# Gated cross-attention with a mixture of experts on eight cores: one front array, 46 zero products, new engine orders

## The chip, the cores and the metric

The kernel runs on all eight cores of one Trainium2 chip (cores 0 to 3 and 4 to 7 are its two dies). Each core takes 4 of the 32 batches and exchanges nothing with the others. The metric is the device time in microseconds (us) of the slowest core. Each core has five engines with an instruction list each: PE (TensorE, matrix products, with PEld for its weight loads), DVE (VectorE), ACT (ScalarE), POOL (GpSimd) and SP (SyncE, which here issues the transfers). A semaphore is a counter by which one list waits for another.

## What is computed

A block with two gated residual steps: cross-attention of 256 rows of x on 77 rows of context, then a feed-forward layer with one shared part (256 wide) and 8 experts (128 wide each), of which every row uses the best two.

```python
qh = (layernorm(x) @ Wq + bq)    # (32, 256, 256), 16 heads of 16
kh = ctx @ Wk + bk               # ctx (32, 77, 128)
vh = ctx @ Wv + bv
attn = softmax(qh @ kh.T / 4)
x = x + tanh(g_xattn) * ((attn @ vh) @ Wo + bo)
h = layernorm(x)
shared = (silu(h @ shared_gate) * (h @ shared_up)) @ shared_down
coef = top2_of(softmax(h @ router))          # zero for the other six
routed = sum_e coef[e] * ((silu(h @ gate[e]) * (h @ up[e])) @ down[e])
x = x + tanh(g_ffn) * (routed + shared)
```

## The kernel before

The code is written engine by engine. Each engine has small helper functions that first wait for semaphores and then issue a few instructions; below them stands one long hand-written list of calls, which alone sets the order of that engine. `scores(b, s)` is step s (0 to 7) of the scores of batch b, `gate_up(b, m)` and `down(b, m)` are chunk m (0 to 9) of the feed-forward layer of batch b (0 and 1 are the shared part, 2 to 9 the experts).

**Transfers.** SP issues, in this order, x of batch 0 (L232), `consts` (L249: identity, key mask, biases and gains, 75 KB), `cT` (L250: the transposed context of all four batches, 154 KB), `wk` (L251, 256 KB), `wv` (L252, 128 KB), `wq` (L253, 256 KB), the bias of the output projection (L254), x of batch 1, `wo`, the router weights, and the feed-forward weights in six pieces of 640 KB. Each has its own semaphore.

**Start of PE.** `keep_warm(42)` (L328) multiplies a tile of zeros by itself 42 times. `keys(g)` (L344), four of them, needs `cT` and `wk` and makes the keys of four heads for all batches. `turn_x(0)` (L320) transposes the normalised rows `xh` with the identity of `consts`; it needs ACT's `norm(0)` (L551), which is released by POOL's `inv_std1(0)` (L916 to L921). `values(h)` (L354), two of them, needs `wv`; `queries(0)` (L336) needs `wq` and the transposed rows; then come the scores (L365).

**Further on.** After a score step, DVE takes maxima (L737), ACT the exponentials (L585); PE transposes the probabilities (`turn_p`, L384), multiplies by the values (`attend`, L397), transposes back (`turn_o`, L406) and projects (`out_proj`, L416). The feed-forward layer is `gate_up` (L466), tanh on ACT (L623; for chunks 3, 6 and 9 the three steps L625 to L628 instead), the gate on DVE (L830) or POOL (L959), the hidden row on DVE (L838), its split into a rounded part (ACT, L638) and the rest (POOL `hidden_lo`, L972), and `down` (L490). Products of the feed-forward layer use each weight twice, as a rounded part and what is left: ACT rounds each of the six pieces (`weights_hi`, L648), and the rest is a subtraction, `weights_lo(0)` on DVE (L858), `weights_lo(1)` to `weights_lo(5)` on POOL (L977). `gate_up(0, 5)` is the first that needs the piece of `weights_lo(4)`, `down(0, 5)` the first that needs `weights_lo(5)`. Router weights go from `route` (L442, L444) through DVE to `turn_coefs` (L474).

Of the kernel before, what the change touches and what calls it, by code (L numbers as in the profile page):

```python
# [74 lines left out]
def build(nc, x, ctx_in, consts_in, bo_in, wq_in, wk_in, wv_in, wo_in, wr_in, wg_in, wu_in, wd_in, out):  # L75
    with ExitStack() as ctx:
        def sb(name, shape, dt=F32):
            return ctx.enter_context(nc.sbuf_tensor(name, shape, dt))
# [218 lines left out]
        def _(pe):  # L297
# [205 lines left out]
            scores(1, 5); turn_p(1, 0, 1); turn_p(1, 0, 2); attend(1, 0); turn_x2(0); scores(1, 6); scores(1, 7)
            turn_p(1, 1, 0); gate_up(0, 0); gate_up(0, 1); turn_p(1, 1, 1); turn_p(1, 1, 2); route(0)
            gate_up(0, 2); attend(1, 1); turn_coefs(0); down(0, 0); turn_x(2); gate_up(0, 3); queries(2)
            turn_o(1); gate_up(0, 4); scores(2, 0); scores(2, 1); out_proj(1); scores(2, 2); down(0, 1)
            gate_up(0, 5); scores(2, 3); scores(2, 4); turn_p(2, 0, 0); gate_up(0, 6); down(0, 2); turn_p(2, 0, 1)
            scores(2, 5); turn_p(2, 0, 2); down(0, 3); gate_up(0, 7); down(0, 4); turn_x2(1); gate_up(0, 8)
            gate_up(0, 9); route(1); scores(2, 6); down(0, 5); scores(2, 7); down(0, 6); attend(2, 0)
            turn_coefs(1); down(0, 7); turn_p(2, 1, 0); turn_x(3); gate_up(1, 0); queries(3); turn_p(2, 1, 1)  # L510
            down(0, 8); turn_p(2, 1, 2); gate_up(1, 1); scores(3, 0); scores(3, 1); down(0, 9); gate_up(1, 2)
            scores(3, 2); gate_up(1, 3); attend(2, 1); gate_up(1, 4); turn_o(2); down(1, 0); gate_up(1, 5)
            scores(3, 3); turn_p(3, 0, 0); down(1, 1); out_proj(2); scores(3, 4); scores(3, 5); down(1, 2)
            turn_p(3, 0, 1); turn_p(3, 0, 2); gate_up(1, 6); down(1, 3); scores(3, 6); gate_up(1, 7); scores(3, 7)
            turn_x2(2); turn_p(3, 1, 0); down(1, 4); down(1, 5); attend(3, 0); gate_up(1, 8); route(2)
            turn_p(3, 1, 1); turn_p(3, 1, 2); down(1, 6); gate_up(1, 9); gate_up(2, 0); attend(3, 1)
# [531 lines left out]
```

## Time and profile before

| | us |
|---|---|
| median of 3 runs | 177.41 (177.01 to 191.09) |
| the profiled execution | 177.6 |
| its span, slowest core (core 3) | 175.6 |
| its span, fastest core (core 1) | 172.0 |
| PE busy on the slowest core | 163.1 (93%) |
| DVE, ACT, POOL busy on it | 97.0, 99.9, 110.8 |

The span is the time from the first to the last instruction of a core; the profiled execution's own time is 2.0 us more than its longest span. A timeline row gives the start of a group of like instructions, how long it lasts, the engine, the line, the tile written and read, and in brackets how long the engine stood idle before it and what ended that. Because products are pipelined, a group's duration reaches a little into the next group: the step from one start to the next is what a group costs on the path. PEclk is the granted TensorE clock as a share of full speed; the two levels are 2.4 and 1.2 GHz.

### The profile page before, as it was taken

The numbers are of one execution on the slowest core, as the hardware profiler recorded it, in microseconds if no ns is written. First come the engines' busy times: TensorE is split into PE (matmuls) and PEld (weight loads), VectorE is DVE, ScalarE is ACT, GpSimd is POOL, SyncE is SP. The second block draws the span as 40 slices with busy tenths as digits, with TensorE's granted clock in tenths as the row PEclk, the third lists the DMA queues.
The fourth block names the chain that finished last, engine by engine and source line by source line (L and its number), as shares of the span: only waits on it lengthen the run. The fifth ranks groups of instructions, "written<-read, shape, count | busy, mean of one in ns | idle before, by whom it ended". The sixth has DMA issues, their size and how long they took to land.

```text
span 175.6 us, 3693 instructions; the slowest of 8 cores (172.0 to 175.6 us)
## 1 busy us (share of the span) xinstructions
PE 163.1 (93%) x1238; PEld 153.6 (87%) x1238; DVE 97.0 (55%) x298; ACT 99.9 (57%) x298; POOL 110.8 (63%) x142
## 2 busy tenths in 40 slices
PE   7598788877999999999999999999999999999993
PEld 7466478756898998999999999999999999999993
DVE  2044868958559288258458527266646462364342
ACT  2235999998936397686565674943317425333440
POOL 8528254999994239997760984343617857688550
PEclk9999999999999999999999999999999999999999
DMA  5996117800000240000250100000061100710001
GB/s 91 252 296 232 40 33 231 301 36 0 0 4 0 49 196 2 6 2 0 32 213 0 60 0 4 2 0 4 2 241 30 33 0 2 243 52 7 4 0 60
DMA packets 6109, 12.11 MB, mean 69 GB/s; under 512 B 709, under 2 KB 3916, under 8 KB 5580
## 3 DMA queue, kind: packets, MB, share of 16 engines
q1 hardware_dynamic: 6092, 11.89, 21.5%
q8 instruction: 10, 0.16, 0.4%
q14 instruction: 7, 0.06, 0.1%
HBM read 10.47 MB, written 1.08 MB: 66 GB/s over the span
## 4 chain that ended last, share of the span: by engine, by line
PE 71%; ACT 8%; DMA 8%; DVE 7%; issue 3%; SPq 1%; POOL 0%; DVEq 0%; ACTq 0%; POOLq 0%
PE ps_gu L466 30%; PE ps_d L490 13%; PE ps_c L397 7%; ACT pr L585 4%; DMA ffn_whole<-coef_scratch 4%; PE ps_c L416 3%; DMA wk<-in_wk 3%; PE ps_s L365 3%; PE ps_c L384 2%; PE ps_a L336 2%; PE ps_s L490 2%; PE ps_b L384 2%; ACT qs L575 1%; PE ps_s L344 1%; DVE wg L858 1%
## 5 line engine op out<-in xcount | busy, mean ns | idle before, releaser
L972 POOL TENSOR_TENSOR h<-hf,h 128x256 fp32r<-128x256 f32 x38 | 27.8, 736 | 15.3 <-ACT h L638 15.0
L466 PE MATMUL ps_gu<-x2T,wg 128*128 128x256 f32 x240 | 36.5, 287 | 0.3 <-issue 0.3
L466 PE MATMUL ps_gu<-x2T,wu 128*128 128x256 f32 x240 | 35.3, 282 | 0.0
L585 ACT ACTIVATE pr<-ps_s,mx 128x77 f32<-128x77 f32 x128 | 30.8, 338 | 6.9 <-DVE mx L737 6.5
L466 PEld LDWEIGHTS ps_gu<-x2T,wg 128*128 128x128 f32 x240 | 31.4, 189 | 0.6 <-issue 0.5
L466 PEld LDWEIGHTS ps_gu<-x2T,wu 128*128 128x128 f32 x240 | 31.6, 188 | 0.0
L490 PE MATMUL ps_d<-wd,h 128*128 128x256 f32 x210 | 31.5, 286 | 0.0
L967 POOL TENSOR_TENSOR hf<-hf,ffn_whole 128x256 f32<-128x256 f32 x32 | 23.3, 736 | 9.4 <-DVE hf L838 6.4
L623 ACT ACTIVATE ffn_whole<-ps_gu 128x256 f32<-128x256 f32 x31 | 11.9, 385 | 29.6 <-PE ps_gu L466 29.6
L490 PEld LDWEIGHTS ps_d<-wd,h 128*128 128x128 f32 x210 | 27.6, 189 | 0.1
L950 POOL TENSOR_TENSOR kbd<-kt,consts 128x616 fp32r<-128x616 f32 x16 | 19.5, 1221 | 11.4 <-DVE kt L721 7.3
L830 DVE SCALAR_TENSOR_TENSOR ffn_whole<-ffn_whole,ps_gu 128x256 f32<-128x256 f32 x31 | 13.0, 420 | 21.1 <-ACT ffn_whole L623 21.0
L838 DVE TENSOR_TENSOR hf<-ps_gu,ffn_whole 128x256 f32<-128x256 f32 x40 | 16.9, 423 | 11.6 <-POOL ffn_whole L959 9.8
L397 PE MATMUL ps_c<-vbd,pT 128*128 128x136 f32 (+1 forms) x160 | 20.1, 279 | 1.5 <-DVE pT L747 1.5
L397 PEld LDWEIGHTS ps_c<-vbd,pT 128*128 128x128 f32 (+1 forms) x160 | 19.2, 189 | 2.0 <-DVE pT L747 2.0
L638 ACT CAST h<-hf 128x256 fp32r<-128x256 f32 x40 | 16.0, 404 | 5.7 <-PE ps_s L490 2.4
L737 DVE TENSOR_REDUCE mx<-ps_s 128x4 f32<-128x308 f32 x32 | 15.1, 473 | 7.4 <-PE ps_s L365 6.9
L365 PE MATMUL ps_s<-kbd,qs 128*128 128x308 f32 x64 | 15.6, 336 | 2.3 <-ACT pr L585 1.5
L959 POOL TENSOR_TENSOR ffn_whole<-ffn_whole 128x256 f32<-128x256 f32 x9 | 6.6, 730 | 13.1 <-ACT ffn_whole L628 12.9
L365 PEld LDWEIGHTS ps_s<-kbd,qs 128*128 128x128 f32 x64 | 9.8, 189 | 4.9 <-DVE qs L730 3.1
L730 DVE SCALAR_TENSOR_TENSOR qs<-ps_a,consts,qs 64x256 fp32r<-64x256 f32 x16 | 7.7, 483 | 6.8 <-ACT qs L575 6.3
L575 ACT ACTIVATE qs<-ps_a,consts 64x256 fp32r<-64x256 f32 x16 | 7.5, 468 | 3.6 <-PE ps_a L336 3.3
(110 smaller groups left out, 243.9 us busy)
## 6 DMA issues: line engine op xcount, KB each, us to landing
ffn_whole<-coef_scratch SPq DMA_DIRECT2D x4, 1024.0 KB, 5.5
ffn_whole<-in_wg SPq DMA_DIRECT2D x2, 640.0 KB, 8.0
ffn_whole<-in_wu SPq DMA_DIRECT2D x2, 640.0 KB, 9.3
ffn_whole<-in_wd SPq DMA_DIRECT2D x2, 640.0 KB, 10.1
x<-in_x SPq DMA_DIRECT2D x4, 256.0 KB, 3.1
out<-x SPq DMA_DIRECT2D x3, 256.0 KB, 2.2
wk<-in_wk SPq DMA_DIRECT2D x1, 256.0 KB, 5.4
wq<-in_wq SPq DMA_DIRECT2D x1, 256.0 KB, 5.5
```

Of the source, the lines that this page charges most:

```text
L365: last = mm(ps_s[:, s % 2, 0:HALF], qs[:, g, t * P:(t + 1) * P], kbd[:, n, g], start=(n == 0), stop=(n == 1))
L397: last = mm(ps_c[:, m * VW:(m + 1) * VW], pT[0:rows, t, at], vbd[0:rows, i, :, m, b], start=(i == 0), stop=(i == NB - 1))
L466: last = mm(ps_gu[:, n_ch % 2, at:at + S], w2[:, w, k, c * P:(c + 1) * P], x2T[:, b % 2, a, k], start=(n == 0), stop=(n == 3 * KD - 1))
L490: last = mm(d_cols(b, t), h2[:, n_ch % HBUF, a, t * P:(t + 1) * P], wd[:, w, column_of(b, m)], start=(m == 0 and n == 0 and (t == 0 or b = ...
L585: last = nc.scalar.activation(pr[:, t, m, at:at + LK], ps_s[:, s % 2, j * LK:(j + 1) * LK], ACT.Exp, bias=mx[:, s, j:j + 1])
L638: nc.scalar.copy(h2[:, n_ch % HBUF, 0], hf[:, n_ch % HBUF]).then_inc(f_hhi, 1)
L737: V.tensor_reduce(mx[:, s], ps_s[:, s % 2, 0:HALF].rearrange("p (j k) -> p j k", j=HPS), AX.X, ALU.max, negate=True).then_inc(a_mx, 1)
L830: V.scalar_tensor_tensor(sg[:, c], th[:, c], 1.0, ps_gu[:, c, 0:S], ALU.add, ALU.mult).then_inc(f_sg_dve, 1)
L838: V.tensor_tensor(hf[:, n_ch % HBUF], ps_gu[:, c, S:2 * S], sg[:, c], ALU.mult).then_inc(f_h, 1)
L950: G.tensor_tensor(kbd[:, :, g].rearrange("p n (j k) -> p n j k", j=HG), kt[:, b, :, g].unsqueeze(2).broadcast_to([P, 2, HG, LK]), key_mask ...
L967: G.tensor_tensor(v, v, coef_rows[b % 2][:, column_of(b, m) - NSH], ALU.mult).then_inc(f_hc, 1)
L972: G.tensor_tensor(h2[:, n_ch % HBUF, 1], hf[:, n_ch % HBUF], f32(h2[:, n_ch % HBUF, 0]), ALU.subtract).then_inc(f_hlo, 1)
```

## The change

**One front transfer.** `consts`, `cT` and `wk` become parts of one array `front` of 128 rows of 970 numbers (485 KB), joined on the host, which one transfer brings right behind x of batch 0. `wv` and `wq` become parts of `wvq` (384 KB), one transfer behind it. SP thus issues two transfers where it issued five. All that waited for `consts`, `cT` or `wk` waits for `front`; what waited for `wv` or `wq` waits for `wvq`.

**46 zero products** instead of 42.

**New orders** on PE, ACT, DVE and POOL. The diff, cut to these (of the lists, only the start of PE's):

```diff
-        wq = sb("wq", [P, KD, D])
-        wk = sb("wk", [P, QG, P])
-        wv = sb("wv", [P, D])
+        wvq = sb("wvq", [P, (1 + KD) * D])
+        wv = wvq[:, 0:D]
+        wq = wvq[:, D:(1 + KD) * D].rearrange("p (k d) -> p k d", k=KD)
+        wk = front[:, CS_W + B * LK:CS_W + B * LK + QG * P].rearrange("p (g c) -> p g c", g=QG)
...
-            sp.dma_start(consts[:], consts_in).then_inc(l_consts, 16)
-            sp.dma_start(cT[:].rearrange("p b k -> p (b k)"), ctx_in).then_inc(l_c, 16)
-            sp.dma_start(wk[:].rearrange("p g c -> p (g c)"), wk_in).then_inc(l_wk, 16)
-            sp.dma_start(wv[:], wv_in).then_inc(l_wv, 16)
-            sp.dma_start(wq[:], wq_in).then_inc(l_wq, 16)
+            sp.dma_start(front[:], front_in).then_inc(l_front, 16)
+            sp.dma_start(wvq[:], wvq_in).then_inc(l_wvq, 16)
...
-                pe.wait_ge(l_c, 16)
-                pe.wait_ge(l_wk, 16)
+                pe.wait_ge(l_front, 16)
...
-            keep_warm(42); keys(0); keys(1); keys(2); turn_x(0); values(0); values(1); queries(0); keys(3)
+            keep_warm(46); keys(0); turn_x(0); keys(1); keys(2); values(0); values(1); queries(0); keys(3); scores(0, 0)
```

The start of PE's list before: the zero products, the keys (`ps_s` and the first `ps_gu`), the transposes of x (`xh`), the values (`ps_b`, `ps_c`), the queries, the last key and the first scores:

```order
L328 MATMUL ps_d<-nought 128x128 x42
L344 MATMUL ps_s<-cT,wk 128x308 x2
L344 MATMUL ps_gu<-cT,wk 128x308
L320 MATMUL ps_a<-consts,xh 128x128 x4
L354 MATMUL ps_b<-wv,cT 77x256 x2
L354 MATMUL ps_c<-wv,cT 77x256 x2
L336 MATMUL ps_a<-xT,wq 128x256 x4
L344 MATMUL ps_gu<-cT,wk 128x308
L365 MATMUL ps_s<-kbd,qs 128x308 x4
```

The same stretch of PE's list now:

```order
L327 MATMUL ps_d<-nought 128x128 x46
L342 MATMUL ps_s<-front 128x308
L319 MATMUL ps_a<-front,xh 128x128 x4
L342 MATMUL ps_s<-front 128x308
L342 MATMUL ps_gu<-front 128x308
L352 MATMUL ps_b<-wvq,front 77x256 x2
L352 MATMUL ps_c<-wvq,front 77x256 x2
L335 MATMUL ps_a<-xT,wvq 128x256 x4
L342 MATMUL ps_gu<-front 128x308
L363 MATMUL ps_s<-kbd,qs 128x308 x4
```

The transposes of x have moved from behind the third key product to behind the first; the rest of the stretch is as it was.

POOL's list before, around `weights_lo(4)`, the second row with `wu`: `wg` is the subtraction of `weights_lo(3)`, `kbd` are keys of batch 2, `h` is `hidden_lo(0, 0)`, `ffn_whole<-ffn_whole` the gate of chunk 3:

```order
L977 TENSOR_TENSOR wg<-ffn_whole,wg 128x2x640
L950 TENSOR_TENSOR kbd<-kt,consts 128x2x308
L938 TENSOR_TENSOR wr<-wr_whole,wr 128x2x8
L977 TENSOR_TENSOR wu<-ffn_whole,wu 128x2x640
L950 TENSOR_TENSOR kbd<-kt,consts 128x2x308 x2
L972 TENSOR_TENSOR h<-hf,h 128x256
L959 TENSOR_TENSOR ffn_whole<-ffn_whole 128x256
```

POOL's list now, from `hidden_lo(0, 0)` on; `hf<-hf,ffn_whole` are three weightings by the router's coefficients:

```order
L970 TENSOR_TENSOR h<-hf,h 128x256
L948 TENSOR_TENSOR kbd<-kt,front 128x2x308 x2
L970 TENSOR_TENSOR h<-hf,h 128x256
L957 TENSOR_TENSOR ffn_whole<-ffn_whole 128x256
L975 TENSOR_TENSOR wu<-ffn_whole,wu 128x2x640
L965 TENSOR_TENSOR hf<-hf,ffn_whole 128x256 x3
L970 TENSOR_TENSOR h<-hf,h 128x256
L948 TENSOR_TENSOR kbd<-kt,front 128x2x308
```

The subtraction of `weights_lo(4)` stood ahead of `hidden_lo(0, 0)` and now stands behind the gate of chunk 3.

DVE's list before, around `weights_lo(0)`, the row with `wg`: `mx<-ps_s` are the maxima of a score step, the first of step 0 of batch 1, the second of step 1:

```order
L710 BN_AGGR mv<-stats 128x2 x2
L753 RECIPROCAL rden<-ps_c 128x16
L759 TENSOR_TENSOR on<-ps_c,rden 128x256
L737 TENSOR_REDUCE mx<-ps_s 128x4
L730 SCALAR_TENSOR_TENSOR qs<-ps_a,consts,qs 64x256
L747 COPY pT<-ps_c 128x512
L747 COPY pT<-ps_b 104x256
L730 SCALAR_TENSOR_TENSOR qs<-ps_a,consts,qs 64x256
L858 TENSOR_TENSOR wg<-ffn_whole,wg 128x2x640
```

DVE's list now:

```order
L751 RECIPROCAL rden<-ps_c 128x16
L757 TENSOR_TENSOR on<-ps_c,rden 128x256
L728 SCALAR_TENSOR_TENSOR qs<-ps_a,front,qs 64x256
L745 COPY pT<-ps_c 128x512
L745 COPY pT<-ps_b 104x256
L735 TENSOR_REDUCE mx<-ps_s 128x4 x2
L856 TENSOR_TENSOR wg<-ffn_whole,wg 128x2x640
L751 RECIPROCAL rden<-ps_c 128x16
L757 TENSOR_TENSOR on<-ps_c,rden 128x256
```

Both maxima now stand ahead of the subtraction.

## Rows read from the trace of the kernel before

**Rows 1.** Cores: span and mean granted TensorE clock of two cores.
```profile
core 1: 172.0 us, clock 1.000
...
core 3: 175.6 us, clock 1.000
```

**Rows 2.** Timeline of PE on core 3: start, us, line, tile, count, [idle before].
```profile
0.99 4.66 PE L328 MATMUL ps_d<-nought 128*128 128x128 bf16 x42 [0.99 <-DVE nought L693]
7.69 2.39 PE L344 MATMUL ps_s<-cT,wk 128*128 128x308 f32 x4 [2.04 <-DMA wk<-in_wk]
...
10.90 1.06 PE L320 MATMUL ps_a<-consts,xh 128*128 128x128 f32 x4
...
14.40 1.89 PE L336 MATMUL ps_a<-xT,wq 128*128 128x256 f32 x8
...
17.36 1.00 PE L365 MATMUL ps_s<-kbd,qs 128*128 128x308 f32 x3 [0.55 <-DVE qs L730]
```

**Rows 3.** Timeline of PE on core 1, the fastest, same columns.
```profile
7.46 1.27 PE L344 MATMUL ps_s<-cT,wk 128*128 128x308 f32 x4 [1.83 <-DMA wk<-in_wk]
...
9.09 0.60 PE L320 MATMUL ps_a<-consts,xh 128*128 128x128 f32 x4
9.53 1.03 PE L354 MATMUL ps_b<-wv,cT 128*77 128x256 f32 x4
...
11.26 1.89 PE L336 MATMUL ps_a<-xT,wq 128*128 128x256 f32 x8
...
14.22 1.00 PE L365 MATMUL ps_s<-kbd,qs 128*128 128x308 f32 x3 [0.55 <-DVE qs L730]
```

**Rows 4.** Timeline of PE on core 0.
```profile
7.84 2.39 PE L344 MATMUL ps_s<-cT,wk 128*128 128x308 f32 x4 [2.94 <-DMA wk<-in_wk]
```

**Rows 5.** Windows on core 0: PE busy, PEclk (granted clock), DMA share, GB/s.
```profile
8.00:10.00 2.00, 2.00 (x4) 0.50 0.93 277
```

**Rows 6.** Timeline of SP's transfer issues on core 3.
```profile
2.20 0.43 SPq L251 DMA_DIRECT2D wk<-in_wk  x1
```

**Rows 7.** DMA issues of core 3: KB each, us from issue to landing.
```profile
wk<-in_wk SPq DMA_DIRECT2D x1, 256.0 KB, 5.4
...
consts<-in_consts SPq DMA_DIRECT2D x1, 75.0 KB, 2.6
```

**Rows 8.** Windows on core 3: busy by engine, PEclk, DMA, GB/s.
```profile
5.00:6.00 1.00, 0.65 (x7) 0.39 (x4) 0.00 (x0) 0.00 (x0) 0.88 (x4) 1.00 1.09 302
```

**Rows 9.** Timeline of ACT on core 3.
```profile
6.84 1.09 ACT L551 ACTIVATE xh<-x,shift,rstd 128x256 f32<-128x256 f32 x2 [4.82 <-POOL shift L921]
```

**Rows 10.** Windows on core 1, columns as in rows 8.
```profile
14.00:45.00 31.00, 25.39 (x165) 21.11 (x166) 22.91 (x57) 29.28 (x89) 23.35 (x21) 1.00 0.35 117
...
55.00:168.00 113.00, 113.00 (x919) 111.52 (x918) 61.85 (x192) 60.56 (x189) 70.60 (x101) 1.00 0.13 46
```

**Rows 11.** Timeline of ACT on core 1.
```profile
32.39 0.98 ACT L585 ACTIVATE pr<-ps_s,mx 128x77 f32<-128x77 f32 x4 [0.40 <-DVE mx L737]
```

**Rows 12.** Timeline of DVE on core 1.
```profile
29.89 2.08 DVE L858 TENSOR_TENSOR wg<-ffn_whole,wg 128x1280 fp32r<-128x1280 f32 x1
```

**Rows 13.** Timeline of POOL on core 1.
```profile
30.57 4.15 POOL L977 TENSOR_TENSOR wu<-ffn_whole,wu 128x1280 fp32r<-128x1280 f32 x1
...
45.66 2.93 POOL L977 TENSOR_TENSOR wu<-ffn_whole,wu 128x1280 fp32r<-128x1280 f32 x1
...
57.29 0.72 POOL L959 TENSOR_TENSOR ffn_whole<-ffn_whole 128x256 f32<-128x256 f32 x1 [4.96 <-ACT ffn_whole L628]
```

**Rows 14.** Timeline of PE on core 1, later.
```profile
56.05 1.89 PE L336 MATMUL ps_a<-xT,wq 128*128 128x256 f32 x8
57.78 0.60 PE L406 MATMUL ps_b<-consts,on 128*128 128x128 f32 x4
58.13 0.95 PE L466 MATMUL ps_gu<-x2T,wg 128*128 128x256 f32 x6
...
59.64 0.72 PE L365 MATMUL ps_s<-kbd,qs 128*128 128x308 f32 x4
```

More of the change, by code:

```diff
@@ L503, in _ @@
[L503 to L516, printed above, removed]
-            turn_coefs(2); gate_up(2, 1); turn_o(3); down(1, 7); down(1, 8); out_proj(3); gate_up(2, 2)
@@ new lines, in _ @@
+            scores(1, 2); turn_o(0); scores(1, 3); out_proj(0); turn_p(1, 0, 0); scores(1, 4); scores(1, 5)
+            turn_p(1, 0, 1); turn_p(1, 0, 2); attend(1, 0); turn_x2(0); scores(1, 6); scores(1, 7)
+            turn_p(1, 1, 0); gate_up(0, 0); route(0); gate_up(0, 1); turn_p(1, 1, 1); turn_p(1, 1, 2)
+            gate_up(0, 2); down(0, 0); turn_coefs(0); attend(1, 1); turn_x(2); gate_up(0, 3); queries(2)
+            down(0, 1); gate_up(0, 4); scores(2, 0); turn_o(1); gate_up(0, 5); gate_up(0, 6); scores(2, 1)
@@ L526, in _ @@
+            down(3, 2); down(3, 3); gate_up(3, 7); down(3, 4); gate_up(3, 8); gate_up(3, 9); down(3, 5)
+            down(3, 6); down(3, 7); down(3, 8); down(3, 9)
         @block.scalar
@@ new lines, in _ @@
+            probs_out(0, 0, 1); probs_out(0, 0, 2); maxima(0, 6); maxima(0, 7); queries_lo(1, 0); queries_lo(1, 1)
+            norm_stats(2); normalise(0, 0); queries_lo(1, 2); probs_out(0, 1, 1); probs_out(0, 1, 2); maxima(1, 0)
+            maxima(1, 1); weights_lo(0); normalise(0, 1); maxima(1, 2); queries_lo(1, 3); maxima(1, 3)
+            residual(0); norm2_stats(0); probs_out(1, 0, 1); probs_out(1, 0, 2); maxima(1, 4); norm_stats(3)
+            maxima(1, 5); x2_lo(0); maxima(1, 6); maxima(1, 7); normalise(1, 0); gate(0, 0); hidden(0, 0); top2(0)
@@ new lines, in _ @@
+            hidden(0, 9); coefs(1); maxima(2, 6); maxima(2, 7); normalise(2, 0); gate(1, 0); hidden(1, 0)
+            gate(1, 1); hidden(1, 1); probs_out(2, 1, 1); x_out(3); probs_out(2, 1, 2); gain_half(); gate(1, 2)
+            queries_lo(3, 0); queries_lo(3, 1); add_up(0, 0); hidden(1, 2); add_up(0, 1); maxima(3, 0)
+            queries_lo(3, 2); hidden(1, 3); normalise(2, 1); maxima(3, 1); maxima(3, 2); gate(1, 4)
+            queries_lo(3, 3); maxima(3, 3); hidden(1, 4); gate(1, 5); residual(2); maxima(3, 4); hidden(1, 5)
@@ new lines, in _ @@
+            maxima(3, 5); norm2_stats(2); maxima(3, 6); probs_out(3, 0, 1); probs_out(3, 0, 2); hidden(1, 6)
+            maxima(3, 7); x2_lo(2); gate(1, 7); normalise(3, 0); probs_out(3, 1, 1); probs_out(3, 1, 2)
+            hidden(1, 7); top2(2); coefs(2); normalise(3, 1); gate(1, 8); hidden(1, 8); hidden(1, 9); gate(2, 0)
+            hidden(2, 0); residual(3); norm2_stats(3); gate(2, 1); hidden(2, 1); gate(2, 2); hidden(2, 2)
+            add_up(1, 0); add_up(1, 1); hidden(2, 3); x2_lo(3); gate(2, 4); hidden(2, 4); gate(2, 5); top2(3)
@@ L1036 @@
     x, context = np.asarray(x), np.asarray(ctx_512)
-    own = [{"x": np.ascontiguousarray(x[c * B:(c + 1) * B]), "ctx": np.ascontiguousarray(context[c * B:(c + 1) * B].reshape(B * LK, DC).T),
-            **every_core} for c in range(NCORES)]
+    own = []
+    for c in range(NCORES):
+        context_t = context[c * B:(c + 1) * B].reshape(B * LK, DC).T
+        own.append({"x": np.ascontiguousarray(x[c * B:(c + 1) * B]),
+                    "front": np.concatenate([consts, context_t, wk], axis=1).astype(np.float32), **every_core})
     nc = bacc.Bacc("TRN2", target_bir_lowering=False, num_devices=NCORES)
```

205 lines of the change are left out of this document (99 added, 106 removed).

## The prediction, made before the changed kernel ran

> **What bounds the kernel now.** I read the cores' spans first, then the timeline of PE on the slowest and the fastest core, then windows of busy time. Core 3 takes 175.6 us, core 1 takes 172.0 [rows 1]: the same program, 3.6 apart. The reader is to see where the 3.6 arises. Core 3 starts its first score at 17.36 [rows 2], core 1 at 14.22 [rows 3]: 3.14 apart. From there to the end it is 175.6 - 17.36 = 158.2 on core 3 and 172.0 - 14.22 = 157.8 on core 1. So a core that reaches its first score later ends later by as much, and the time is that of the core that starts worst.
>
> Two things make a start bad. First, every core waits for `wk`: PE stands idle 2.04 us on core 3 and 1.83 on core 1 until it has landed [rows 2, 3]. Second, the clock. On core 1 four records of key products take 1.27 us, on core 3 and core 0 2.39 [rows 2 to 4]; core 0's granted clock is 0.50 in that stretch, the 1.2 GHz level [rows 5]. Core 3's clock row says 1.00 throughout [rows 1], but its products take as long as core 0's at 0.50, so I go by the durations. On core 3 the four transposes take 1.06 against 0.60, and the keys, transposes and values together 14.40 - 7.69 = 6.71 against 11.26 - 7.46 = 3.80 on core 1 [rows 2, 3]. Core 0 had idled 2.94 us for `wk` before it ran at the lower level [rows 4].
>
> After the start there are two stretches. From 14 to 45 us ACT is busy 29.28 of 31.00 and PE 25.39; from 55 to 168 PE is busy 113.00 of 113.00 [rows 10]. Orders can close ACT's 1.72 idle in the first stretch and gain nothing in the second, unless they break it.
>
> **The front transfer and the early transposes.** What moves on PE: the keys can start when `front` lands, no longer when `wk` does. `wk` is issued at 2.20 and lands 5.4 later, at 7.6 [rows 6, 7]. `front` is issued where `consts` was, two issue slots of about 0.48 (0.43 and the gap) earlier, at 1.24; `consts` landed 2.6 later, at 3.84 [rows 7]. Late bound: the same bytes lie ahead of the last byte of `wk` as before, 7.6. Early bound: the 410 KB that come behind `consts` at the 302 GB/s of the best nearby window [rows 8], 1.36 us, so 5.2. I take the middle, 6.4. Either way the next bound is another: ACT's normalisation of x ends at 6.84 + 1.09 = 7.93 [rows 9], and neither the vector work ahead of it nor POOL's depends on `front`. One key product takes (9.09 - 7.46) / 3 = 0.54 at the full clock, so it costs nothing if `front` lands by 7.4.
>
> From 7.93, at the full clock: transposes 9.53 - 9.09 = 0.44; two keys 1.09; values 11.26 - 9.53 = 1.73 [rows 3]. The queries start at 7.93 + 0.44 + 1.09 + 1.73 = 11.19. From there to the first score it is 14.22 - 11.26 = 2.96 on core 1 and 17.36 - 14.40 = 2.96 on core 3, so 14.15. The slowest core gains 17.36 - 14.15 = **3.2 us**, if it runs at the full clock; core 1 itself gains 0.07. Almost all of the gain is thus that of the slow cores, which must come up to where core 1 is. Why they should: with `front` at 6.4 the idle time between the zero products and the first key is about 0.8 us, not 2.0 to 2.9, and the first key product stands in the middle of what is left. `wvq` is issued one slot behind `front`; `wq`, its last part, is behind the same bytes as before and is first needed by the values at 9.46.
>
> The Trainium skill ("TensorE: Matmul & The Clock Gate", Part 4: PE-mode transpose) says that the full clock does not engage for transposes. By that rule the four transposes would take core 3's 1.06 and the sum would be 0.5 higher, 174.6. The trace of core 1, with 0.60, does not agree.
>
> **Four more zero products.** 42 take 4.66 us at the worst [rows 2], 0.11 each, so 0.44 more, inside a wait that lasts until `front` lands: the zero products end at 6.1. Cover: the wait for `front`; were it to land at 5.2, the 0.9 would still end before 7.93 - 0.54. Cost 0.
>
> **Fewer issues on SP.** Three issues less, 1.4 us, bring x of batch 1 and the later weights forward by as much at most; nothing waits for them on the path to the first score. Cost 0.
>
> **The orders from 14 to 55 us.** On DVE the maxima of step 1 of batch 1 go ahead of the subtraction `weights_lo(0)`, which takes 2.08 [rows 12]. ACT, the bound of this stretch, waited 0.40 for just these maxima [rows 11]: -0.4. Of ACT's other idle time, 1.72 - 0.40 = 1.32, I take a sixth, -0.2, since most of its waits stand in both orders. Bounds: 0 and -1.7.
>
> On POOL the subtraction `weights_lo(4)` goes behind the gate of chunk 3, and `gate_up(0, 5)` waits for it. Before, it ran at 45.66, far ahead. Now the path from the start of `queries(2)` behind `gate_up(0, 3)` is: gate starts 57.29 - 56.05 = 1.24 later, takes 0.72, then the subtraction 2.93, or 4.15 as the first one did beside DVE's [rows 12, 13]: 4.9 to 6.1. PE has in that time the queries 1.73 (57.78 - 56.05), `turn_o` 0.35, a `gate_up` 1.51 (59.64 - 58.13), one score 0.3 and `down(0, 1)`, six products like half a `gate_up`, 0.75 [rows 14]: 4.6. So the wait is 0.3 to 1.5; I take the 2.93 row, since DVE has no such long operation there: +0.3. Behind the wait stand `gate_up(0, 6)` and all that follows on PE, which is the bound there, so it would not be hidden.
>
> Orders together: -0.4 - 0.2 + 0.3 = **-0.3** (bounds -1.7 and +1.5).
>
> **The sum** goes against the profiled execution's own 177.6 (0.2 over the median of the runs shown): 177.6 - 3.2 - 0.3 + 0 = **174.1**.
>
> **The rivals.**
> - *The orders close ACT's idle wholly.* For it: ACT is busy 94% of the stretch, and what it waits for are small operations of DVE. Against it: PE's wait for POOL. -1.7 in place of -0.3: 172.7.
> - *One core is at the lower clock behind the zero products.* For it: the zero products still end before `front` lands, eight cores must all escape, and core 0 fell after an idle stretch. Against it: the stretch is shorter. At the lower level two keys cost 2/3 of 10.90 - 7.69 = 3.21, so 2.14 in place of 1.09, and the transposes 0.46 more: 1.5, so 175.6. If that core stays low through the values, as core 3 did, its queries start at 7.93 + 2.14 + 3.50 (14.40 - 10.90) = 13.57, 0.83 before core 3's: 177.6 - 0.8 - 0.3 = 176.5.
> - *The change does nothing at the start.* `front` lands at 7.6 as `wk` did and one core stays low: key 1.07 from 7.69, then 2.14 and 3.50: 14.40, as before; 177.6 - 0.3 = 177.3.
> - *The other side: POOL holds PE.* The three subtractions that POOL has up to `gate_up(0, 5)` (`weights_lo(2)` to `(4)`) each run at 4.15 in place of 2.93: 3.7 on PE at `gate_up(0, 5)`. 174.1 + 3.7 = 177.8. It decides from a wait of 3.5 there. Against it: only the first of the subtractions took so long.
>
> **How the numbers follow.** All cores at the full clock, 174.1 (own range 173.2 to 175.0): 0.50. A core at the lower clock, 175.6 to 176.5: 0.27. Idle closed, 172.7: 0.13. Nothing at the start, 177.3: 0.05. POOL holds PE, 177.8: 0.05. The range from 172.7 to 176.6 takes in the first three and leaves out the last two and some tails. About 2% is what a measurement of this kernel can tell from no change: 173.9 and 181.0 from the median of 177.41. Faster by over 2%: the 0.13 and 0.21 of the first case's 0.50, 0.34. Slower by over 2% needs the POOL wait at twice its price, 0.03. Within: 0.63.
>
> **What would show it.** On every core the transposes of x start at about 7.9 and the first score at about 14.2, and the spans lie within 1 us of one another; `front` lands before 7.4. A core whose key records take 1.2 us for two, or whose first score starts after 15.5, is the second rival. PE's idle time ahead of `gate_up(0, 5)` shows the POOL step: 0.3, or 3.5. ACT's wait for the maxima of step 1 of batch 1 should be gone. The prediction is wrong at its root if the time from first score to end differs from 157.8 to 158.2 by over 1.5: then the orders did more, or less, than I read.

## The result, and the profile after

| | before | changed |
|---|---|---|
| median | 177.21 (4 executions, 176.72 to 191.09) | 193.03 (4 executions, 192.80 to 193.28) |
| ratio | 1 | 1.0882, 95% interval 1.0823 to 1.0941 |
| profiled execution | 177.6 | 193.28 |
| spans of its cores | 172.0 to 175.6 | 172.9 to 191.3 |

The changed kernel is 8.8% slower in the executions on record; 174.1 was forecast. The cores' spans, the first view to read, answer to [rows 1]:

```profile
core 0: 190.9 us, clock 0.834
core 1: 189.8 us, clock 0.840
core 2: 174.8 us, clock 0.990
core 3: 174.7 us, clock 0.990
core 4: 172.9 us, clock 1.000
core 5: 174.5 us, clock 0.990
core 6: 191.1 us, clock 0.835
core 7: 191.3 us, clock 0.833
```

Four cores end within 2 us of one another at 172.9 to 174.8, as before; the other four, the pairs 0 and 1, 6 and 7, take 16 us more at a mean clock of 0.83 to 0.84. Windows of PE on core 0 (busy, PEclk, DMA share, GB/s), which answer to [rows 5], show when:

```profile
11.00:12.00 1.00, 1.00 (x6) 1.00 0.93 325
...
13.00:14.00 1.00, 0.79 (x3) 0.81 0.94 284
...
60.00:70.00 10.00, 10.00 (x68) 0.81 0.26 107
160.00:170.00 10.00, 10.00 (x77) 0.81 0.32 107
176.00:186.00 10.00, 10.00 (x86) 1.00 0.01 2
```

The granted clock is 1.00 until near 13 us, then 0.81 (neither of the two levels: 0.81 of 2.4 GHz) through nearly the whole of the busy part, and 1.00 again behind 176. On this core the time from the first `gate_up` to the end is 143.0 us, on core 2, at 1.00, 128.2: 14.7 of the 16. Most of these kernels have executions in which a pair of cores stays at 0.81 for some 160 us; the comparisons below leave those out, but all four executions of the changed kernel on record were such, so the 1.0882 sets executions with such a pair against executions without. Where no pair is at 0.81 there are two results for the changed kernel: 176.66 and 176.91 us in two executions (run f2, the kernel before beside them 176.39 to 177.79), and a ratio of 0.9967 (0.9904 to 1.0031) in run g3. So the change itself is worth nothing that could be measured, and what it costs on record is the clock.

Now the start on a core that kept the full clock, core 4. Its row answers to [rows 3]:

```profile
0.99 5.09 PE L327 MATMUL ps_d<-nought 128*128 128x128 bf16 x46 [0.99 <-DVE nought L691]
6.84 0.79 PE L342 MATMUL ps_s<-front 128*128 128x308 f32 x2 [0.76 <-DMA front<-in_front]
7.98 0.66 PE L319 MATMUL ps_a<-front,xh 128*128 128x128 f32 x4 [0.36 <-ACT xh L549]
...
9.52 1.02 PE L352 MATMUL ps_b<-wvq,front 128*77 128x256 f32 x4
...
11.24 1.89 PE L335 MATMUL ps_a<-xT,wvq 128*128 128x256 f32 x8
...
14.21 1.07 PE L363 MATMUL ps_s<-kbd,qs 128*128 128x308 f32 x4 [0.55 <-DVE qs L728]
```

And on core 3 of the same execution, in the place of [rows 2], its timeline and then one window as in [rows 5]:

```profile
0.99 4.46 PE L327 MATMUL ps_d<-nought 128*128 128x128 bf16 x46 [0.99 <-DVE nought L691]
7.45 0.84 PE L342 MATMUL ps_s<-front 128*128 128x308 f32 x2 [2.00 <-DMA front<-in_front]
8.08 1.06 PE L319 MATMUL ps_a<-front,xh 128*128 128x128 f32 x4
...
12.95 1.89 PE L335 MATMUL ps_a<-xT,wvq 128*128 128x256 f32 x8
...
15.91 1.08 PE L363 MATMUL ps_s<-kbd,qs 128*128 128x308 f32 x4 [0.55 <-DVE qs L728]
```

```profile
8.00:10.00 2.00, 2.00 (x8) 0.51 1.04 280
```

Core 4 does what the working said, step by step: transposes at 7.98 (7.93 forecast), queries at 11.24 (11.19), first score at 14.21 (14.15). Core 3 idles 2.00 us for `front` and then runs at 0.51, the 1.2 GHz level; its first score comes 1.7 later. Core 5 falls too, though `front` reaches it early: it idles 0.59 for `front` and 1.16 more behind the first key, for `xh`.

```profile
6.04 0.79 PE L342 MATMUL ps_s<-front 128*128 128x308 f32 x2 [0.59 <-DMA front<-in_front]
7.98 1.10 PE L319 MATMUL ps_a<-front,xh 128*128 128x128 f32 x4 [1.16 <-ACT xh L549]
```

Further on, core 4's PE, DVE and POOL (the three views that answer to [rows 12 to 14]):

```profile
24.18 2.57 PE L395 MATMUL ps_c<-vbd,pT 128*128 128x136 f32 x20 [0.28 <-DMA vbd<-vn]
...
34.26 0.66 PE L404 MATMUL ps_b<-front,on 128*128 128x128 f32 x4 [1.99 <-DVE on L757]
...
52.46 0.38 PE L472 MATMUL ps_a<-front,coef 128*8 128x128 f32 x2 [0.70 <-DVE coef L822]
...
62.01 0.97 PE L464 MATMUL ps_gu<-x2T,wg 128*128 128x256 f32 x6 [0.16 <-POOL wu L975]
```

```profile
30.03 3.56 DVE L856 TENSOR_TENSOR wg<-ffn_whole,wg 128x1280 fp32r<-128x1280 f32 x1
...
33.78 0.42 DVE L757 TENSOR_TENSOR on<-ps_c,rden 128x256 f32<-128x256 f32 x1
```

```profile
29.33 2.90 POOL L975 TENSOR_TENSOR wu<-ffn_whole,wu 128x1280 fp32r<-128x1280 f32 x1
32.20 2.51 POOL L931 TENSOR_TENSOR x<-x,bo_gained 128x512 f32<-128x512 f32 x1
```

DVE's subtraction `weights_lo(0)` takes 3.56 us, where it took 2.08 [rows 12]; POOL's first takes 2.90, where it took 4.15 [rows 13]. They have changed places: POOL began first (29.33 against 30.03) and DVE's ends 1.4 us behind POOL's, where before DVE began first. Behind DVE's stands `on`, and `turn_o(0)` on PE waits 1.99 us for it (0.37 in that place before). The windows of core 2, which had kept the full clock and waits 2.03 there, show what can follow such a wait:

```profile
32.00:34.00 2.00, 0.14 (x1) 1.00 0.00 0
...
36.00:38.00 2.00, 2.00 (x6) 0.50 0.00 0
```

Busy 0.14 of 2 us, then 0.50 of the clock. Core 4 waited as long and stayed at 1.00. The wait for `gate_up(0, 5)` is the row at 62.01: 0.16.

For the rest, this decomposition of cores that kept the full clock to the end serves as a map. Each number is read from the timeline of PE; "gate_up" is the first one.

| kernel (core) | first score | first score to gate_up | gate_up to end | span |
|---|---|---|---|---|
| before (1) | 14.22 | 29.98 | 127.8 | 172.0 |
| transfers alone, e1 (7) | 13.17 | 29.99 | 126.8 | 170.0 |
| orders and 46 zero products alone, e2 (5) | 14.20 | 30.71 | 128.8 | 173.7 |
| changed (4) | 14.21 | 30.76 | 127.9 | 172.9 |
| changed, biased(0) back, e7 (4) | 14.21 | 30.09 | 128.2 | 172.5 |

### The profile page after: what moved, and what is told of

Same layout as the page of the kernel before. It is cut to its first block, busy times and chain, and to the rows that moved or that the text cites. A ratio compares the mean times of both kernels' runs of the same rounds, so it can differ in the third digit from the quotient of the medians.

```text
span 191.3 us, 3694 instructions; the slowest of 8 cores (172.9 to 191.3 us)
## 1 busy us (share of the span) xinstructions
PE 181.0 (95%) x1242; PEld 171.5 (90%) x1242; DVE 100.7 (53%) x298; ACT 100.5 (53%) x298; POOL 110.4 (58%) x142
## 4 chain that ended last, share of the span: by engine, by line
PE 85%; DVE 4%; ACT 4%; POOL 3%; issue 3%; DVEq 0%; POOLq 0%; ACTq 0%
PE ps_gu L464 33%; PE ps_d L488 15%; PE ps_c L395 10%; PE ps_c L414 5%; PE ps_a L335 4%; PE ps_s L363 4%; PE ps_b L382 2%; PE ps_c L382 2%; POOL vbd L939 2%; ACT pr L583 2%; PE ps_s L488 2%; DVE wg L856 1%; PE ps_a L426 1%; PE ps_a L442 1%; PE ps_a L319 1%
## 5 line engine op out<-in xcount | busy, mean ns | idle before, releaser
L464 PE MATMUL ps_gu<-x2T,wg 128*128 128x256 f32 x240 | 39.7, 307 | 0.3 <-issue 0.3
L464 PEld LDWEIGHTS ps_gu<-x2T,wg 128*128 128x128 f32 x240 | 35.3, 217 | 0.8 <-issue 0.5
L488 PE MATMUL ps_d<-wd,h 128*128 128x256 f32 x210 | 35.3, 308 | 0.0
L464 PEld LDWEIGHTS ps_gu<-x2T,wu 128*128 128x128 f32 x240 | 35.0, 216 | 0.0
L488 PEld LDWEIGHTS ps_d<-wd,h 128*128 128x128 f32 x210 | 31.0, 217 | 0.2
L965 POOL TENSOR_TENSOR hf<-hf,ffn_whole 128x256 f32<-128x256 f32 x32 | 23.4, 737 | 13.3 <-DVE hf L836 13.3
L395 PE MATMUL ps_c<-vbd,pT 128*128 128x136 f32 (+1 forms) x160 | 24.1, 315 | 1.2 <-DVE pT L745 1.2
L395 PEld LDWEIGHTS ps_c<-vbd,pT 128*128 128x128 f32 (+1 forms) x160 | 22.9, 222 | 2.0 <-DVE pT L745 2.0
L948 POOL TENSOR_TENSOR kbd<-kt,front 128x616 fp32r<-128x616 f32 x16 | 19.5, 1223 | 8.9 <-PE ps_s L363 4.6
L414 PE MATMUL ps_c<-wo,oT 128*128 128x256 f32 x32 | 10.5, 488 | 0.0
L728 DVE SCALAR_TENSOR_TENSOR qs<-ps_a,front,qs 64x256 fp32r<-64x256 f32 x16 | 7.7, 484 | 4.5 <-ACT qs L573 4.1
```

Of the source, the lines that this page charges most:

```text
L395: last = mm(ps_c[:, m * VW:(m + 1) * VW], pT[0:rows, t, at], vbd[0:rows, i, :, m, b], start=(i == 0), stop=(i == NB - 1))
L414: last = mm(ps_c[:, t * D:(t + 1) * D], oT[:, m, t * P:(t + 1) * P], wo[:, m], start=(m == 0), stop=(m == KD - 1))
L464: last = mm(ps_gu[:, n_ch % 2, at:at + S], w2[:, w, k, c * P:(c + 1) * P], x2T[:, b % 2, a, k], start=(n == 0), stop=(n == 3 * KD - 1))
L488: last = mm(d_cols(b, t), h2[:, n_ch % HBUF, a, t * P:(t + 1) * P], wd[:, w, column_of(b, m)], start=(m == 0 and n == 0 and (t == 0 or b = ...
L948: G.tensor_tensor(kbd[:, :, g].rearrange("p n (j k) -> p n j k", j=HG), kt[:, b, :, g].unsqueeze(2).broadcast_to([P, 2, HG, LK]), key_mask ...
L965: G.tensor_tensor(v, v, coef_rows[b % 2][:, column_of(b, m) - NSH], ALU.mult).then_inc(f_hc, 1)
```

## The experiments

Four chips served: chip 1 for e1 to e4 and f1 to f4, chip 2 for e5 to e8, chip 3 for e9 to e11, chip 4 for g1 to g3. Which one ran the executions on record isn't known. "A pair at 0.81" means one that stays there for over 100 us.

### Which part of the change does it: e1 to e4

e1, the transfers alone: the changed kernel with the lists of all engines, and with them the 42 zero products, from before. The start of PE's list:

```diff
-            keep_warm(46); keys(0); turn_x(0); keys(1); keys(2); values(0); values(1); queries(0); keys(3); scores(0, 0)
+            keep_warm(42); keys(0); keys(1); keys(2); turn_x(0); values(0); values(1); queries(0); keys(3)
...
```

> The kernel before with the transfers of the change alone (front and wvq, their waits), with the engine orders and the 42 zero products of before. Theory A, that the fall of the granted clock to 0.81 on pairs of cores comes from the start, where front lets all cores reach the queries at the full clock at one time: pairs at 0.81 from about 13 us on, spans of 189 to 191 us on them, a time of about 192. Theory B, that it comes from the new orders: no core at 0.81, a time of 174.5 to 176. Theory C, that it comes from the four more zero products: as B.

e2, the orders and the 46 zero products alone: the kernel before with the changed lists of all engines.

```diff
-            keep_warm(42); keys(0); keys(1); keys(2); turn_x(0); values(0); values(1); queries(0); keys(3)
+            keep_warm(46); keys(0); turn_x(0); keys(1); keys(2); values(0); values(1); queries(0); keys(3); scores(0, 0)
...
```

> The kernel before with the new orders and the 46 zero products, but its own five front transfers. Theory A: the key products wait for wk until 7.0 to 7.8 as before and the cores come to the queries apart, so no pair at 0.81 beyond what the kernel before shows, a time of 176 to 178. Theory B: pairs at 0.81, about 192. Theory C: pairs at 0.81, about 192.

e3, the changed kernel with the number of zero products of before:

```diff
-            keep_warm(46); keys(0); turn_x(0); keys(1); keys(2)
+            keep_warm(42); keys(0); turn_x(0); keys(1); keys(2)
```

> The changed kernel with 42 zero products in place of 46. Theory A: the zero products end 0.4 us earlier, the wait for front grows by 0.4 and nothing else changes: pairs at 0.81, about 192 to 193. Theory B: the same, about 193. Theory C: no core at 0.81, 174.5 to 177.

e4, the kernel before with that of the change:

```diff
-            keep_warm(42); keys(0); keys(1); keys(2); turn_x(0)
+            keep_warm(46); keys(0); keys(1); keys(2); turn_x(0)
```

> The kernel before with 46 zero products in place of 42. Theory A: as before, 177.2 within 1 us, no pair at 0.81. Theory B: the same. Theory C: pairs at 0.81, about 192.

Measured, as ratios to the kernel before: e1 0.9897 (0.9793 to 1.0001), its fastest execution 174.8; e2 1.0152 (1.0052 to 1.0252); e3 1.0074 (1.0036 to 1.0113); e4 without a ratio, its executions without a pair at 0.81 from 175.9 to 180.7. A pair at 0.81 came in 1 of 6, 2 of 6, 5 of 12 and 4 of 8 executions, and in 6 of 17 of the kernel before beside them. So none of A, B and C holds as written: no single part brings the pairs, and no part is free of them. What does come out is the rest: the transfers are the gain and the orders the loss (the interval of e1 just reaches 1; e10 and e11 below, 0.9936 and 0.9880, are clear of it). The start of e1 on core 7:

```profile
6.34 1.30 PE L342 MATMUL ps_s<-front 128*128 128x308 f32 x4 [1.36 <-DMA front<-in_front]
...
8.00 0.64 PE L319 MATMUL ps_a<-front,xh 128*128 128x128 f32 x4
...
10.20 1.89 PE L335 MATMUL ps_a<-xT,wvq 128*128 128x256 f32 x8
...
13.17 1.15 PE L363 MATMUL ps_s<-kbd,qs 128*128 128x308 f32 x4 [0.55 <-DVE qs L728]
```

All three keys fit in ahead of the transposes, which start at 8.00, and the first score comes at 13.17, 1.04 before the changed kernel's on a core at the full clock. By the table, the orders cost 30.76 - 29.99 = 0.8 up to the first `gate_up` and 127.9 - 126.8 = 1.1 behind it. The transfers also shorten the last part, by 1.0 with the orders of before (127.8 to 126.8) and by 0.9 with the new ones (128.8 to 127.9). Over other cores that kept the full clock it is 127.5 to 128.0 before (also in e4 and f1) and 126.7 to 127.0 with the transfers (e1, e8, e11, f4), so a gain of 0.4 to 1.2 is real. Why is open; no run looked at it.

### The transposes of x: e6

The changed kernel with the keys ahead of the transposes, as before:

```diff
-            keep_warm(46); keys(0); turn_x(0); keys(1); keys(2); values(0)
+            keep_warm(46); keys(0); keys(1); keys(2); turn_x(0); values(0)
```

> The changed kernel with one thing undone: keys(0), keys(1), keys(2) ahead of turn_x(0), as before the change. Theory: front lands early enough for all three keys ahead of 7.98, so the early transposes put two key products behind xh that had room ahead of it: on a core at the full clock the first score comes at 13.2 in place of 14.2, and its span is 1.0 shorter than 172.9, so 171.9. Rival, my own prediction's reading: front lands too late for that, first score 14.2 either way, no difference.

Measured: 1.0012 (0.9967 to 1.0058) of the kernel before. On core 0, with `front` at 6.36, the first score comes at 13.32, as the theory said; but the span is 172.7, not 171.9. PE's timeline there:

```profile
13.32 1.07 PE L363 MATMUL ps_s<-kbd,qs 128*128 128x308 f32 x4 [0.57 <-DVE qs L728]
...
23.83 2.57 PE L395 MATMUL ps_c<-vbd,pT 128*128 128x136 f32 x20 [0.80 <-DMA vbd<-vn]
...
33.96 0.66 PE L404 MATMUL ps_b<-front,on 128*128 128x128 f32 x4 [2.03 <-DVE on L757]
```

Some 0.5 of the 0.9 is lost at 23.83: `attend(0, 0)` waits 0.80 for the spread of the values, which SP issues behind DVE's `ones`. That is another edit of the new lists: `ones` stood in DVE's list ahead of the statistics of batch 1 and now stands behind `keys_lo(2)`. Its memset runs at 13.01 on core 4 of the changed kernel (10.87 on core 1 before), SP's twelve issues start at 13.22 (12.07), and there `attend(0, 0)` waits 0.28. In e6 the issues start at 12.86, only 0.36 earlier than in the changed kernel, and `attend(0, 0)` starts 0.35 earlier (23.83 against 24.18). Half of the theory is shown, the start; that the span follows is not.

### DVE and POOL: e7

The changed kernel with one pair of calls on POOL in the order of before:

```diff
-            keys_spread(1, 3); weights_lo(1); biased(0); weights_lo(2); wr_lo(); biased(1); inv_std2(0)
+            keys_spread(1, 3); biased(0); weights_lo(1); weights_lo(2); wr_lo(); biased(1); inv_std2(0)
```

> The changed kernel with one thing undone: on POOL biased(0) ahead of weights_lo(1), as before the change. Theory: DVE's subtraction weights_lo(0) takes 3.56 in place of 2.08 because POOL's weights_lo(1) began ahead of it (29.33 against 30.03); with POOL's later by 1.3, DVE's takes 2.1 to 2.7, turn_o(0) waits 0.4 to 1.1 in place of 1.99, the time from first score to gate_up(0, 0) is 29.6 to 30.2 in place of 30.8, and the granted clock does not fall to 0.50 near 36 us. Rival: DVE's subtraction is long because both maxima stand ahead of it and it merely starts late; then it stays at 3.5 and turn_o(0) waits 2.0.

The timelines of DVE, POOL and PE on core 4 of e7:

```profile
29.92 2.06 DVE L856 TENSOR_TENSOR wg<-ffn_whole,wg 128x1280 fp32r<-128x1280 f32 x1
```

```profile
29.36 1.27 POOL L931 TENSOR_TENSOR x<-x,bo_gained 128x512 f32<-128x512 f32 x1
30.59 4.15 POOL L975 TENSOR_TENSOR wu<-ffn_whole,wu 128x1280 fp32r<-128x1280 f32 x1
```

```profile
32.69 0.66 PE L404 MATMUL ps_b<-front,on 128*128 128x128 f32 x4 [0.52 <-DVE on L757]
```

DVE begins first and takes 2.06, POOL takes 4.15, and `turn_o(0)` waits 0.52. From first score to the first `gate_up` it is 30.09 in place of 30.76 (of this 0.67 the span keeps 0.4, 172.5 against 172.9), and no core of the profile falls to 0.50 near 36 us. The ratio is 0.9938 (0.9915 to 0.9960), the executions without a pair at 0.81 lie at 176.0 to 176.5. The theory is shown: of the two subtractions the one that begins later pays, 1.5 (DVE) or 1.2 (POOL).

The rows also say how. The two engines take turns. In the changed kernel POOL's subtraction ends at 32.23 and DVE's, begun at 30.03, ends 1.36 behind it. In e7 DVE's begins at 29.92, while POOL is at `biased(0)` (the row at 29.36), and ends at 31.98, 1.39 behind the start of POOL's next operation at 30.59; POOL's subtraction then ends 2.76 behind DVE's, at 34.74, and it takes 2.90 when it is first. So DVE's subtraction is a matter of about 1.4 us, and the rest of its 2.06 or 3.56 is waiting for POOL; the 1.4 comes back on all eight cores of both profiles, the 2.8 on all eight of e7. The Trainium skill ("SBUF — State Buffer", SBUF: two separate sides) says that DVE, in an operation with two inputs from SBUF, and GpSimd, in one that reads SBUF, have a shared pair of ports which is a lock for a whole instruction: whoever starts first gets it, the other blocks. By that rule the later one ends its own duration behind the earlier one. The trace agrees for both engines: 1.36 against 1.39 for DVE, 2.76 against 2.90 for POOL.

The order of before doesn't protect a core that starts late: on core 3 of e1 (span 177.8) and core 7 of e11 (177.7) POOL's subtraction began first, DVE's took 4.13 and 3.77, and `turn_o(0)` waited 2.80 and 2.44.

### The pairs at 0.81: e5, e8 to e11

e5 is the changed kernel unaltered.

> The changed kernel once more, unaltered. If the fall of pairs of cores to a granted clock of 0.81 belongs to the change (theory A), every execution has a pair at 0.81 and takes 192.8 to 193.3. If it belongs to the chip and falls on any of these kernels in some of the executions (theory D; the kernel before had it in 6 of the 17 timed beside the last four), some executions have none, and these take 176 to 179.5 as with 42 zero products, where no pair of cores is at 0.81.

6 of 6 executions had a pair at 0.81 (192.72 to 195.70), the kernel before 2 of 20 on the same chip.

e8 is e1 with 60 zero products:

```diff
-            keep_warm(42); keys(0); keys(1); keys(2); turn_x(0)
+            keep_warm(60); keys(0); keys(1); keys(2); turn_x(0)
```

> The transfers of the change with the orders of before, and 60 zero products in place of 42. Theory: with 42, half of the cores fell to 1.2 GHz in the 2 us between the zero products and front, and reached their first score at 15.5 to 17.3 in place of 13.2; with 60 the zero products reach to between 5.8 and 7.4 and the idle time is under 1.2, so all cores reach the first score at 13.2 to 13.7, spans are 170.0 to 171, and the time without a pair at 0.81 is 172 to 173. Rival: the fall is not from this idle time, and cores at 172.5 to 174 and times of 174.8 to 176.2 stay.

The cores' spans of e8:

```profile
core 0: 170.0 us, clock 1.000
...
core 3: 170.2 us, clock 1.000
core 4: 188.1 us, clock 0.841
...
core 7: 187.5 us, clock 0.841
```

8 of 8 executions had a pair at 0.81. The theory on the start is shown all the same: no core of the profile fell to 0.50 at the start, all first scores came at 13.2 to 14.0, and the cores that stayed at 1.00 ended at 170.0 to 170.9, within 1 us. The theory A2, that both cores of a pair must have kept the full clock, was formed here: in the changed kernel's profile the pairs 0, 1 and 6, 7, none of which fell at the start, are those at 0.81, and of the pairs 2, 3 and 4, 5 one core each was at 0.51.

e9 is the changed kernel with 8 zero products, e10 is e1 with 8, e11 is e1 unaltered:

```diff
-            keep_warm(46); keys(0); turn_x(0); keys(1); keys(2)
+            keep_warm(8); keys(0); turn_x(0); keys(1); keys(2)
```

> The changed kernel with 8 zero products in place of 46. Theory A2: a pair of cores falls to a granted clock of 0.81 only when both its cores run the key, value and query products at the full clock from the start; the zero products are what brings them there. With 8, every core runs these products at 1.2 GHz, as core 3 did before, and none falls to 0.81 in any execution; first scores come at 15.5 to 17.5 in place of 14.2, spans are 175 to 177, the time 177 to 179. Rival D: the fall belongs to the chip and not to the start; then pairs at 0.81 stay in most executions, as in all 10 of the changed kernel so far, and the time is 193 or more.

> The transfers of the change, the orders of before, 8 zero products. By theory A2 no pair at 0.81 in any execution, first scores at 15.5 to 17.4 on all cores, spans of 172.5 to 174.2, a time of 175 to 176.2, under the kernel before. Rival D: pairs at 0.81 in some executions, 190 there.

> The transfers of the change, the orders of before and 42 zero products once more, beside the two others on one chip. By theory A2 each core either keeps the full clock from its zero products or falls to 1.2 GHz, by chance, so some executions have a pair at 0.81 (1 of 6 in the first run) and the rest 174.8 to 180.5. If none of 6 or more has one, the theory's link to the start is weaker.

e9 had a pair in 1 of 12 (the rest 178.3 to 179.9), e10 in none of 12 (176.0 to 177.4, ratio 0.9936, 0.9906 to 0.9966), e11 in 1 of 7 (ratio 0.9880, 0.9807 to 0.9954). That looked like A2, but the chip was another one.

### Chip or kernel: f1 to f4, g1 to g3

f1 is the kernel before with 60 zero products; f2 and g3 are the changed kernel, f3 is e9, f4 and g2 are e8, g1 is f1:

```diff
-            keep_warm(42); keys(0); keys(1); keys(2); turn_x(0)
+            keep_warm(60); keys(0); keys(1); keys(2); turn_x(0)
```

> The kernel before, its five front transfers and its orders, with 60 zero products. Theory A2 (a pair falls to 0.81 when both its cores are at the full clock from their zero products on): with 60, no core falls to 1.2 GHz in the wait for wk, so pairs at 0.81 in most executions, 190 to 191.5, though nothing of the transfers or orders is changed. Theory A (the one front transfer, which brings the cores to the queries together): none or few, as before, and 174 to 176.

> The changed kernel, unaltered, beside the next on one chip. A2: pairs at 0.81 in nearly every execution, 192.7 to 193.3. Rival D (the share belongs to the chip): the same share as the other three of this call.

> The changed kernel with 8 zero products, on the same chip. A2: pairs at 0.81 in none or one of the executions, the rest 178.3 to 179.9. Rival D: as many as the changed kernel has.

> The transfers of the change, the orders of before, 60 zero products, on the same chip. A2: pairs at 0.81 in nearly every execution, 190.3 to 190.7, and first scores at 13.2 to 14.0 on all cores. Rival D: the same share as the changed kernel with 8 zero products.

f1 had no pair in 6 executions, though no core fell at the start: first scores at 13.8 to 15.1, 0.9889 (0.9850 to 0.9928). f2 had pairs in 4 of 6, f3 in 3 of 9, f4 in 1 of 6 (0.9844, 0.9811 to 0.9876), the kernel before in 1 of 15. So A2 has fallen twice: the full clock from the start does not suffice (f1, f4), and it is not needed (f3). The length of the idle time ahead of the first key does not decide the clock either: with 60 zero products no core of the five profiles e8, f1, f4, g1 and g2 ran its first keys at 1.2 GHz, though PE idled up to 2.27 us for them (core 7 of g1). The same kernel, e8 and f4, had 8 of 8 on chip 2 and 1 of 6 on chip 1.

> The kernel before with 60 zero products once more, beside the two others. After the last four runs theory A2 has fallen (all cores at the full clock and no pair at 0.81 in 6 executions). Theory F: besides the full clock an early front is needed, which brings the cores of a pair to the same products within some 0.1 us; here wk lands on each core at another time, so again no pair at 0.81, 174.5 to 176.2. Rival D: the chip alone decides; then the same share of executions as the two others have.

> The transfers of the change, the orders of before, 60 zero products. It had pairs at 0.81 in 8 of 8 executions on one chip and in 1 of 6 on another. Theory F: more often than the kernel before with 60 zero products; 174.0 to 174.7 where there is none. Rival D: the same share as that.

> The changed kernel, unaltered, on the same chip. It had pairs at 0.81 in 14 of 16 executions. Theory F: in most of these too; where there is none, 176.6 to 177.0. Rival D: the same share as the kernel before with 60 zero products.

On chip 4 no kernel had a long pair at all, not one of 41 executions. Instead the cores 0 to 3 went to 0.81 for some 4 to 13 us at a time, in the profiles of all three; the windows of PE on core 0 of g3:

```profile
14.00:20.00 6.00, 4.70 (x22) 0.81 0.38 130
...
30.00:90.00 60.00, 55.46 (x431) 1.00 0.10 34
...
128.00:135.00 7.00, 7.00 (x55) 0.81 0.05 15
```

g1 was 0.9866 (0.9802 to 0.9930), g2 0.9785 (0.9715 to 0.9855), g3 0.9967 (0.9904 to 1.0031) of the kernel before. Theory F can't be told from rival D here. Over all runs, executions with a pair at 0.81:

| kernel | chip 1 | chip 2 | chip 3 | chip 4 |
|---|---|---|---|---|
| before | 7 of 32 | 2 of 20 | 1 of 23 | 0 of 17 |
| before, 46 / 60 zero products | 4 of 8 / 0 of 6 | | | – / 0 of 6 |
| orders and 46 zero products alone, e2 | 2 of 6 | | | |
| transfers alone, 8 / 42 / 60 | – / 1 of 6 / 1 of 6 | – / – / 8 of 8 | 0 of 12 / 1 of 7 / – | – / – / 0 of 6 |
| changed | 4 of 6 | 6 of 6 | | 0 of 12 |
| changed, 8 / 42 zero products | 3 of 9 / 5 of 12 | | 1 of 12 / – | |
| changed, e6 / e7 | | 5 of 13 / 5 of 10 | | |

Shown: the kernel decides a part on one and the same chip (chips 1 and 2, down: the changed kernel has it in 10 of 12 where the kernel before has 9 of 52). The share of one kernel also differs from chip to chip (each row, across), but the time of the run may have a part in that: on chip 1 the kernel before had it in 6 of 17 executions beside e1 to e4 and in 1 of 15 beside f1 to f4. Which part of the change raises the share stays open: on chip 1 the transfers alone had 1 of 6, the orders with 46 zero products 2 of 6 and 46 zero products alone 4 of 8, none clearly off the 6 of 17 beside them.

### The fastest version

The transfers of the change with the orders of before and 60 zero products (f4, g2) are 1.6% and 2.2% faster than the kernel before, but stood at 190.65 on chip 2, with a pair at 0.81 in all 8 executions. The kernel before with 60 zero products (f1, g1) is 1.1% and 1.3% faster, with no pair at 0.81 in 12 executions on two chips.

## Why the prediction was wrong, point by point

**The clock after the start.** The step that failed is the time from the first score to the end, which the sum took as it stood, 157.8 to 158.2, but for -0.3. No term and no rival let the clock change there. On core 0 of the result it is 190.9 - 14.22 = 176.7, over 18 us more, which by the prediction's own sign makes it wrong at its root; on core 4, at the full clock, it is 158.7. The 191.09 among the three times of the kernel before pointed to it, and I worked from the profiled execution alone. The 16 us of the result are this. The range from 172.7 to 176.6 misses the executions without a pair at 0.81 too, by 0.1 to 0.3 on chip 1, for the reasons that follow.

**The sum's first term, -3.2.** Its working was right for a core at the full clock, to 0.06 us in each of three places; `front` landed between the two bounds (first keys at 5.88 to 7.45). What failed is the step that the slow cores "must come up to where core 1 is". It rested on an idle time of 0.8 us before the first key. Core 4 had that, 0.76. Where the clock rises within the zero products they end sooner (4.46 us on cores 3 and 5, 5.09 on core 4), and `front` landed as late as 7.45: core 3 idled 2.00, as before, and fell. Core 5 idled 0.59 for `front`, but then 1.16 for `xh`, since the new order leaves one key ahead of the transposes, and fell too. Nor is a short idle time enough: on core 5 of f2 it was 0.86, and the first key ran at 1.2 GHz:

```profile
6.94 1.40 PE L342 MATMUL ps_s<-front 128*128 128x308 f32 x2 [0.86 <-DMA front<-in_front]
```

Without a pair at 0.81 (f2) the slowest first score is 16.07, not 14.15: the term is 17.36 - 16.07 = -1.3. This was the second rival (0.27), with the time it named nearly reached: f2 176.7 and 176.9, against 175.6 to 176.5. That it came so near is in part luck: its worse case has the first score at 13.57 + 2.96 = 16.53 and 157.9 from there to the end; the slowest core of f2 has 16.07 and 158.7.

**The early transposes.** I priced two key products behind the transposes, 1.09, as if they had to be there. With `front` at 6.4 they fit ahead of `xh`: e1 and e6 have their first score at 13.2 to 13.3. On a core at the full clock the new order gives up to 1.0 us of the front transfer back, the less the later `front` lands, and nothing at 7.45 by the same steps (an estimate: 7.45 and three keys at 0.54 and the transposes at 0.44 end at 9.5 in either order). My own middle value for `front` said so, and I did not carry it through.

**The orders, -0.3.** Wrong in sign: +0.8 up to the first `gate_up` and +1.1 behind it, against the transfers alone. ACT's wait of 0.40 for the maxima [rows 11] is gone, as forecast, and brought nothing: POOL's subtraction now begins ahead of DVE's, which grew by 1.5 and took `on` along. I had seen the 4.15 on POOL and its cause, the overlap with DVE, but read it as a price of POOL's alone, not as one that changes sides with who begins first; the edit that did it, `biased(0)` behind `weights_lo(1)`, had no term in the sum. Nor had `ones`. Behind the first `gate_up` the wait of `turn_coefs(0)` for the coefficients (0.70, the row at 52.46; before, PE waited 0.36 a step further on, for ACT's copy of them) and POOL's 0.16 are half of the 1.1; the other half was not taken apart.

**POOL at `gate_up(0, 5)`.** 0.16 against 0.3: the mechanism was right, the size half of the forecast, and the rival with 3.7 did not come.

**Zero products and issues at 0.** Neither shows a cost in the timeline of the start. Whether 46 of them change the clock afterwards is not shown: e4 had a pair at 0.81 in 4 of 8 executions, the kernel before beside it in 6 of 17.

## What to carry to other kernels

Where DVE and POOL each have a long operation on two arrays near one time, look which begins first: an edit that moves another, short operation can swap them, and the one that begins later pays, which hurts where it is on the path. An input that arrives earlier only helps if what it feeds is put into the gap that it opens. And where cores of one program differ by their clock, a change of the start has to be judged on several chips: with 42 or 46 products of zeros ahead of the data some cores ran their first products at 1.2 GHz, and with 60 none did, for first scores of 13.2 to 14.0 us in e8 against 13.2 to 17.3 with 42 in e1.

## What the runs showed of the hardware

A pair of neighbouring cores can be granted 0.81 of the clock from near 13 us on for some 160 us, while the other pair of the same die stays at 1.00 and all do the same work; on one chip it came and went within 4 to 13 us on four cores. How often depends on the kernel, and differs from chip to chip (table above). The Trainium skill ("TensorE: Matmul & The Clock Gate", Part 1, Seeing it yourself) tells of a limit on peak current that takes the whole of a die to 13/16 of the clock, 1.95 GHz. The trace agrees in size, 0.81, and not in extent: in the profile of the changed kernel cores 0 and 1 are at 0.83 to 0.84 in the mean, cores 2 and 3 at 0.99.

An idle stretch of PE in the middle of the kernel can bring the 1.2 GHz level back on a core that had kept the full clock since the start. Core 2 of the changed kernel waited 2.03 us at `turn_o(0)` and was at 0.50 in the window from 36 to 38 us; its `gate_up` came 1.6 us later than core 4's (46.56 against 44.97, with first scores at 14.20 and 14.21). But the wait does not decide it alone: core 4 waited 1.99 and did not fall, and core 2 of f4 waited 0.40 and did. Over all 20 profiles, 30 of the 74 cores that waited 1.49 us or more there went to 0.50 between 30 and 48 us, and 7 of the 86 that waited 0.53 or less.

DVE and POOL do not run two such subtractions side by side. Whichever is second does its own 1.4 us (DVE) or 2.8 us (POOL) when the other has ended (e7).
